# Token shift of the layer input inside the turn, and the sum of q's rotary products on VectorE

**Profile.** How to read it: one execution, slowest core, us unless ns; L and a number is a source line. 1 busy time by engine, 2 the same in 40 slices (tenths; PEclk the granted TensorE clock), 3 DMA queues, 4 the chain that set the end, 5 groups by cost and what they waited for, 6 DMA issues and landing times.

```text
span 675.9 us, 25994 instructions; the slowest of 8 cores (667.3 to 675.9 us)
## 1 busy us (share of the span) xinstructions
PE 580.9 (86%) x10661; PEld 461.8 (68%) x10661; DVE 509.8 (75%) x1035; ACT 506.5 (75%) x1121; POOL 486.6 (72%) x309
## 2 busy tenths in 40 slices
PE   4127168899999999999999999999999999999883
PEld 2016146577777777777777777778777878787672
DVE  7986246888788887788777888778887777778533
ACT  2412138778899988999988999889998888986720
POOL 2673277888778887789977888877888687686301
PEclk9657577999999999999999999999999898988976
DMA  7200222422343352433523334334335221212200
GB/s 192 84 32 1 58 67 82 108 61 58 75 94 99 100 134 68 99 101 100 127 61 90 87 89 114 78 74 94 99 101 133 69 62 45 65 42 60 71 8 14
DMA packets 46506, 53.95 MB, mean 80 GB/s; under 512 B 15797, under 2 KB 27957, under 8 KB 46389
## 3 DMA queue, kind: packets, MB, share of 16 engines
q1 hardware_dynamic: 45141, 51.62, 30.2%
q10 hardware_dynamic: 1248, 0.66, 0.4%
HBM read 19.30 MB, written 0.33 MB: 29 GB/s over the span
## 4 chain that ended last, share of the span: by engine, by line
PE 58%; DMA 11%; POOL 7%; DVE 6%; issue 3%; ACT 2%; POOLq 0%; DVEq 0%; ACTq 0%
PE bank L1095 16%; DMA x_tok<-x_tok 11%; PE bank L1040 9%; PE bank L1143 8%; PE bank L1155 8%; PE sim L1132 6%; PE bank L1075 5%; PE bank L1171 3%; POOL rn L747 2%; POOL rot_k L688 1%; POOL rot_k L684 1%; PE bank L1150 1%; PE bank L1181 1%; DVE x_tok L964 1%; POOL rot_k L757 1%
## 5 line engine op out<-in xcount | busy, mean ns | idle before, releaser
L747 POOL TENSOR_TENSOR rn<-ss,neghalf 128x16 f32<-128x16 f32 x60 | 174.3, 2904 | 43.1 <-DVE ss L888 41.8
L845 ACT ACTIVATE prob<-sim,off,qsc 128x64 f32<-128x64 f32 x480 | 145.1, 441 | 1.5 <-DVE off L912 1.0
L684 POOL TENSOR_TENSOR rot_k<-k_tok,tab 128x1024 f32<-128x1024 f32 x30 | 71.1, 2370 | 53.7 <-DVE k_tok L898 53.7
L886 DVE TENSOR_REDUCE ss<-sq 128x16 f32<-128x1024 f32 x60 | 73.2, 1219 | 46.1 <-ACT sq L809 46.1
L1095 PE MATMUL bank<-w_hi,xs_hi 128*128 128x512 f32 x180 | 87.4, 486 | 8.8 <-DVE rot_q L688 5.1
L688 POOL TENSOR_TENSOR rot_k<-k_tok,tab 128x512 f32<-128x512 f32 x60 | 75.5, 1281 | 0.0
L1095 PE MATMUL bank<-w_lo,xs_hi 128*128 128x512 f32 x180 | 73.4, 408 | 0.0
L1095 PE MATMUL bank<-w_hi,xs_lo 128*128 128x512 f32 x180 | 73.2, 407 | 0.0
L757 POOL TENSOR_TENSOR rot_k<-rot_k 128x1024 f32<-128x1024 f32 x30 | 71.0, 2365 | 2.4
L1040 PE MATMUL bank<-turn_sb,rot_q 128*128 128x128 f32 x480 | 67.0, 288 | 1.7 <-DVE oT L933 1.7
L1143 PE MATMUL bank<-wo_sb,oT 128*128 128x128 f32 x480 | 63.0, 286 | 0.0
(11 more groups left out here) (149 smaller groups left out, 1306.5 us busy)
## 6 DMA issues: line engine op xcount, KB each, us to landing
v_win<-v_tok SPq DMA_DIRECT2D x180, 128.0 KB
w_whole<-wqkv SPq DMA_DIRECT2D x18, 512.0 KB, 4.4
v_win<-v_tok SPq DMA_DIRECT2D x108, 64.0 KB
wo_sb<-wo SPq DMA_DIRECT2D x6, 512.0 KB, 5.0
w_sb<-w SPq DMA_DIRECT2D x6, 384.0 KB, 5.6
w_sb<-w2b SPq DMA_DIRECT2D x6, 192.0 KB, 5.6
x<-x SPq DMA_DIRECT2D x30, 31.8 KB
x_tok<-x_tok SPq DMA_DIRECT2D x25, 31.8 KB
```

The costliest lines, as they stand in the source:

```text
L684: eng.tensor_tensor(heads(dst[:, 0, :]), heads(src), tab[:, b, n, t, :].unsqueeze(1).to_broadcast([P, m, DH]), ALU.mult)
L747: nc.gpsimd.tensor_tensor(rn[:, w, :], ss[:, w, :], neghalf[:], ALU.pow).then_inc(rn_ready[w], 1)
L845: i = nc.scalar.activation(prob[:, h, :], sim[:, h % 2, (h // 2) * KEYS:(h // 2 + 1) * KEYS], ACT.Exp, bias=off[:, h:h + 1], scale=qsc[:, ...
L886: nc.vector.tensor_reduce(ss[:, w, :], heads(sq[:]), AX, ALU.add).then_inc(ss_ready[w], 1)
```

**Old kernel.**

- median of 3 runs: 675.23 us (673.85 to 680.92)
- profiled execution, own time: 677.74 us
- its span: 675.9 us, slowest of 8 cores (667.3 to 675.9)
- TensorE busy: 580.9 us (86%), 10661 instructions
- VectorE busy: 509.8 us (75%), 1035 instructions
- ScalarE busy: 506.5 us (75%)
- GpSimd busy: 486.6 us (72%)
- granted clock of the slowest core's die, cores 0 to 3: 0.917 to 0.923
- the turn of the input, x30: first at 80.5 us, last at 603.8 us

**Task.**

```python
def shift_tokens(t):                      # half of the channels comes from the token before
    a, s = jnp.split(t, 2, -1)
    s = jnp.pad(s, ((0, 0), (1, 0), (0, 0)))[:, :-1]
    return jnp.concatenate([a, s], -1)

def attn_layer(x, Wqkv, qs, ksc, Wo):     # 16 heads of 64, window 32
    qkv = x @ Wqkv
    q, k, v = ...
    q = l2norm(q) * qs
    k = l2norm(k) * ksc
    q = q * cos * scale + rotate_half(q) * sin * scale
    k = k * cos * inv + rotate_half(k) * sin * inv
    out = local_attention(q, k, v)
    return out @ Wo

for i in range(6):
    x = attn_layer(shift_tokens(x), Wqkv[i], q_scale[i], k_scale[i], Wo[i]) + x
    x = ffn_layer(shift_tokens(x), ln_g[i], ln_b[i], W1[i], b1[i], W2[i], b2[i]) + x
```

**Change tried.** The part of the input from the token before is no longer copied by DMA. The high 64 channels of x_tok come first in the tile's turn; the turned tile is written one column to the right in PSUM, a product with the last column of the identity puts the last token of the tile before into column 0, and VectorE reads rows 0 to 63 one column earlier than rows 64 to 127, in two instructions for each part. The projection waits for the high part, and for the low part only ahead of the third product. After the two rotary products of q, VectorE adds them, and TensorE turns the sum alone. The rows of Wqkv are reordered on the host.

```diff
-        x_tok = sb("x_tok", [P, NT, 3, C // 2])
+        x_tok = sb("x_tok", [P, NT, 2, C // 2])
+        none_before = sb("none_before", [P, C // 2])
...
-        xs_ps = bank[6][:, 3 * P:4 * P]
+        xs_ps = bank[6][:, HALF - P - 1:HALF]
...
-                    if tile(s - 4) and s - 4 < LAST:
+                    if tile(s - 4) and (s - 4) % NT == NT - 1 and layer(s - 4) + 2 < DEPTH:
                         wait_tile(sp, f_added, s - 4)
-                        shift_rows(x_tok, s - 4, x_shifted)
-                        if (s - 4) % NT == NT - 1 and layer(s - 4) + 2 < DEPTH:
-                            load_rest(sp, layer(s - 4) + 2)
+                        load_rest(sp, layer(s - 4) + 2)
...
                 def rotate_q(g, h):
-                    rotate(nc.vector, rot_q[:, :, h * HALF:(h + 1) * HALF], bank[h][:], g, 0).then_inc(q_rotated[h], 1)
+                    both = rot_q[:, :, h * HALF:(h + 1) * HALF]
+                    rotate(nc.vector, both, bank[h][:], g, 0).then_inc(q_rotated[h], 1)
+                    wait_tile(dve, q_rotated[h], g)
+                    nc.vector.tensor_tensor(both[:, 0, :], both[:, 0, :], both[:, 1, :], ALU.add).then_inc(q_summed[h], 1)
...
-                    nc.vector.tensor_copy(xs_hi[:, n % 2, :].bitcast(F32R), xs_ps).then_inc(xs_high, 1)
+                    own, before = (slice(DH, P), slice(1, P + 1)), (slice(0, DH), slice(0, P))
+                    for rows, cols in (own, before):
+                        i = nc.vector.tensor_copy(xs_hi[rows, n % 2, :].bitcast(F32R), xs_ps[rows, cols])
+                    i.then_inc(xs_high, 1)
                     wait_tile(dve, xs_high, n)
-                    nc.vector.tensor_tensor(xs_lo[:, n % 2, :].bitcast(F32R), xs_ps, xs_hi[:, n % 2, :],
-                                            ALU.subtract).then_inc(xs_split, 1)
+                    for rows, cols in (own, before):
+                        i = nc.vector.tensor_tensor(xs_lo[rows, n % 2, :].bitcast(F32R), xs_ps[rows, cols], xs_hi[rows, n % 2, :],
+                                                    ALU.subtract)
+                    i.then_inc(xs_split, 1)
...
                 def turn_q(g, h):
-                    wait_tile(pe, q_rotated[h], g)
+                    wait_tile(pe, q_summed[h], g)
-                    turn(h, [[rot_q[:, a, cols(i)] for a in range(2)] for i in pairs_of(h)], tq_done[h])
+                    turn(h, [[rot_q[:, 0, cols(i)]] for i in pairs_of(h)], tq_done[h])
...
                 def project(g, what, h):
-                    wait_tile(pe, xs_split, g)
+                    wait_tile(pe, xs_high, g)
...
+                        if x_ is xs_lo:
+                            wait_tile(pe, xs_split, g)
...
                 def turn_input(n):
-                    if n < NT:
-                        pe.wait_ge(x_shifted[int(n in GROUPS[1])], 32)
-                    else:
-                        e = n - NT
-                        pe.wait_ge(x_shifted[e % 2], 32 + shifts_of_parity(e))
+                    wait_tile(pe, f_added, n - NT)
                     wait_tile(pe, xs_split, n - 1)
-                    nc.tensor.transpose(xs_ps, x_tok[:, n % NT, 1:3, :].rearrange("p a c -> p (a c)"), ident).then_inc(x_turned, 1)
+                    t = n % NT
+                    before = x_tok[:, t - 1, 0, :] if t else none_before[:]
+                    nc.tensor.matmul(xs_ps[0:DH, 0:1], before, ident[:, P - 1:P], start=True, stop=True, skip_group_check=True)
+                    nc.tensor.matmul(xs_ps[:, 1:P + 1], x_tok[:, t].rearrange("p a c -> p (a c)"), ident, start=True, stop=True,
+                                     is_transpose=True, skip_group_check=True).then_inc(x_turned, 1)
...
-        "wqkv": f["Wqkv"], "qk_rows": qk_rows, ...
+        "wqkv": f["Wqkv"][:, order], "qk_rows": qk_rows, ...
```

More of the change, by code:

```diff
@@ L67, in heads @@
             return ap.rearrange("p (h d) -> p h d", d=DH)
-        x_tok = sb("x_tok", [P, NT, 3, C // 2])
-        x_rows = x_tok[:, :, 0:2, :].rearrange("p t a c -> p t (a c)")
+        x_tok = sb("x_tok", [P, NT, 2, C // 2])
+        x_rows = x_tok[:].rearrange("p t a c -> p t (a c)")
+        none_before = sb("none_before", [P, C // 2])
         x_in = sb("x_in", [P, NT, C])
@@ L101, in build @@
         out_stored = sem("out_stored")
-        x_shifted = [sem(f"x_shifted{i}") for i in range(2)]
         wqkv_loaded = [sem(f"wqkv_loaded{i}") for i in range(2)]
@@ L244, in _ @@
                     load_third(sp, 0, 2)
[L245 to L251, removed]
                 @block.gpsimd
                 def _(pool):
-                    nc.gpsimd.memset(x_tok[0:1, 0, 2, :], 0.0)
+                    nc.gpsimd.memset(none_before[:], 0.0)
                     nc.gpsimd.memset(neghalf[:], -0.5)
@@ L597, in build @@
         q_rotated = [sem(f"q_rotated{h}") for h in range(2)]
+        q_summed = [sem(f"q_summed{i}") for i in range(2)]
         ss_ready = [sem(f"ss_ready_{n}") for n in "qk"]
@@ L1303 @@
         "woT": r["Wo"].T, "wkeyT": r["Wkey"].T, "wrecT": r["Wrec"].T, "wvalT": r["Wval"].T,
-        "wqkv": f["Wqkv"], "qk_rows": qk_rows, "wo": f["Wo"], "l_par": l_par, "w1": w1p, "w2b": w2b,
+        "wqkv": f["Wqkv"][:, order], "qk_rows": qk_rows, "wo": f["Wo"], "l_par": l_par, "w1": w1p, "w2b": w2b,
         "turns": eye, "mask": mask_constants().astype(ml_dtypes.bfloat16),
```

**Outcome.** The edit cost 4.2% of the run time.

The changed kernel takes 703.75 us, median of 4 runs (702.73 to 704.34), against 674.54 us before (673.72 to 680.92): ratio 1.0425, 95% interval 1.0386 to 1.0464. The forecast was 653 us. The profiled execution has a span of 700.9 us, and its 8 cores lie between 698.1 and 700.9 us.

What follows compares the result with a forecast made beforehand. TensorE, VectorE and ScalarE were to meet near 16.5 us per tile. Half of TensorE's gain, 30 x 0.7 = 21 us, and some 2 us at the start come off 674.54 us: likeliest 653 us, 8 in 10 between 638 and 669.

Steps and rivals of the forecast that it cites:

- The sum on VectorE: In each tile, VectorE's two sums of q, 128x512, take 1.3 us together, scaled from 1.218 us on 1024 columns.
- Half of the gain of TensorE is kept: In the layer loop, TensorE alone would go from 18.0 to 16.7 us per tile; 0.7 us of that is kept.
- TensorE has value products to do before it turns q, so the sum should not be waited for: After q's rotary products, TensorE still has value products before turning q, so no wait for the sum; no size given.
- The token shift: Per tile: 0.38 us copy wait goes, column product adds at most 0.13 us, split 0.58 us; start some 2 us earlier.
- The strongest way to the other side: VectorE's order limits the loop: idle absorbs only 1.0 of 1.9 us added, 18.9 us per tile, 702 us; slower: 0.07.

**Why the prediction was wrong.**

The main cause of the loss: VectorE's two added sums of q stand ahead of the gated values, the input of the feed-forward's last product, that TensorE waits for (40.6 us in 28 waits, against 2.2 us before), and the second runs into GpSimd's rotation of k, so that it takes 1.72 us instead of 0.69 us. The whole change measured 703.75 us. With the sums left out, and only the first product of q turned, it measured 662.47 us, so the sums cost 41.3 us. Of these, about 29 us are the collision: cutting GpSimd's rotation to one head gave 670.14 us with the sums and 658.35 us without them, a cost of about 12 us for two sums that do not collide.

Point by point:

- The sum on VectorE was forecast at 1.3 us per tile, scaled from the multiplication of k (1.218 us on 1024 columns). That is the term that was mis-sized: measured 72.0/30 = 2.4 us per tile, 0.69 us for the first half and 1.72 us for the second. The size for an undisturbed sum was right (0.69 us, 0.65 us forecast). The row it was scaled from could not show a collision, because GpSimd waits idle for exactly that multiplication, and starts its rotation when it ends.
- "Half of the gain of TensorE is kept" failed. The turns saved were worth nothing: 662.47 us with 8 turns fewer per tile and no sum, against 662.16 us with all 16 and the new shift alone. TensorE was 98% busy before and became 4% less busy than with the new shift alone, but a tile took the same 17.9 us, and the saved time turned into waits for ScalarE and VectorE (9.0 us for qT and 13.5 us for oT). The chain of waits reads as a ring through ScalarE's exponentials that closes at the same period; no run tested that ring by itself.
- "TensorE has value products to do before it turns q, so the sum should not be waited for" was right of the wait itself and missed the point. No turn of q waits for the sum in the trace; the gated values stand behind it in VectorE's order, and for those TensorE waited 40.6 us, 28 times, where it had waited 2.2 us.
- The token shift was judged about rightly. With the shift alone the kernel took 662.16 us, 0.9835 of before (0.9788 to 0.9881). The first turn came some 8 us earlier (2 us forecast). A tile took 17.86 us, against 18.04 us on the slowest core before and 17.93 us on a core at a higher clock; the wait that went is 0.38 us per tile in the window the forecast read and 7.3/30 = 0.24 us over the whole loop, and 0.28 us of column product came (at most 0.13 us forecast).
- The strongest way to the other side was what happened: VectorE's order as the limit, 18.9 us per tile and 702 us in the forecast, 19.28 us and 703.75 us measured. It got 7 chances in 100. Its size agrees partly by luck: VectorE's busy time rose by more (about 2.6 us against 1.9 us), more of its idle time took it up (1.3 us, from 3.3 to 2.0 us, against 1.0), and the loop started 6 to 9 us earlier, which it did not count.

That the collision is one with GpSimd, and nothing in the form of the sum, is shown twice: with GpSimd's rotation cut, and with k scaled after q's second half and all work kept, all 60 sums took 0.69 us. The second of these still took 740.38 us: TensorE then waited 45.4 us for the rotated k, and GpSimd had 30% of the chain of waits, against 3% in the changed kernel. So this way of moving the collision away costs more than it saves; no other order was tried.

On the hardware side, the trace has the second sum ending 0.56 us after GpSimd's product, as if it had waited for it in full. The Trainium skill, "SBUF — State Buffer", section "Who interferes with whom", says that a VectorE instruction with two SBUF inputs contends with a GpSimd instruction that reads SBUF; its section "SBUF: two separate sides" says that the one that starts first has the shared pair of ports for its whole length. The trace agrees for the products of k: 1.72 us for the sum against 0.69 us, while the rotary products of q on 128x256, with one input in PSUM, took 0.41 us at least and 0.42 us at most. It does not agree for the power on 128x16: the first sum of a tile took 0.69 us beside it, all 30 times, 29 of them wholly within its 2.90 us.

By that rule the second sum could have been priced ahead: it starts while GpSimd's product of 2.37 us is under way and can end only after it. The sum starts 1.22 us into the product, which gives at most 2.37 - 1.22 + 0.69 = 1.84 us, against 1.72 us measured. The trace of the kernel before had a sign of this, an instruction of VectorE on 16 columns whose median is 0.19 us and which once took 2.33 us beside GpSimd's sum of k:

```profile
130.21 2.33 DVE L888 TENSOR_SCALAR ss<-ss 128x16 f32<-128x16 f32 x1
...
130.16 2.35 POOL L757 TENSOR_TENSOR rot_k<-rot_k 128x1024 f32<-128x1024 f32 x1
```

Not tried: a sum with one product in PSUM, which should be free of the collision if two SBUF inputs are what it needs; the kernel uses all its PSUM banks. Nor was a sum behind the gated values in VectorE's order, so what the order alone costs is read from the waits.

**What to carry to other kernels.**

Where the busiest engine is at 98% and the next at 91%, first measure what its saving is worth by leaving the work out without moving it anywhere: here that was 0 us. When work moves to VectorE, look in the timeline at what GpSimd does at that very time if both inputs lie in SBUF, and price the instruction at the rest of GpSimd's instruction plus its own length; that bound was 0.12 us too long for the sum here. And ask what stands behind it in that engine's order, not only who reads its result.

**What the runs showed of the hardware.**

- A VectorE sum of two SBUF operands, 128x512 fp32, takes 0.69 us, or 1.72 us when it starts 1.22 us into GpSimd's 128x1024 fp32 product of 2.38 us; GpSimd's next two half products go from 2.54 to 2.94 us.
- A VectorE tensor-scalar operation in place on 128x16 fp32 takes 0.17 us alone and 1.96 us when it starts 0.42 us into GpSimd's 128x1024 sum. It has one SBUF input, so two inputs are not the only way into the collision.
- VectorE instructions with an input in PSUM kept their length beside GpSimd (the 128x256 rotary product 0.412 to 0.418 us, all 120), and a GpSimd power on 128x16, 2.90 us long, did not hold up the sum (0.69 us, 30 of 30).
- On VectorE, splitting a 128x128 copy or subtraction into two of 64x128 doubles its time (0.29 us each, as long as the whole), so half the partitions save nothing.
